# Attention: the row maxima's trip through HBM is issued on GpSimd's queue, between its splits of q and k

**Profiler page.** How to read it: one execution, slowest core, us unless ns; L and a number is a source line. 1 busy time by engine, 2 the same in 40 slices (tenths; PEclk the granted TensorE clock), 3 DMA queues, 4 the chain that set the end, 5 groups by cost and what they waited for, 6 DMA issues and landing times.

```text
span 4059.9 us, 93768 instructions
## 1 busy us (share of the span) xinstructions
PE 3765.0 (93%) x27888; PEld 2500.8 (62%) x27888; DVE 3040.9 (75%) x7991; ACT 2195.2 (54%) x4713; POOL 1542.1 (38%) x2997
## 2 busy tenths in 40 slices
PE   6999999799997999998999799999759999999997
PEld 4777777699884565557888555555433444444435
DVE  3777777688876888756888688887657888888848
ACT  3666666333323666663333166666524777777775
POOL 2344344364444555424444344443341112211105
PEclk8999999799997999988999799999976999999999
DMA  4111111122214444421122344444011111111101
GB/s 127 53 42 52 52 42 53 43 84 80 77 65 94 96 91 92 91 51 74 74 83 83 75 98 91 94 95 82 1 37 33 29 32 34 31 31 34 34 3 42
DMA packets 129906, 251.05 MB, mean 62 GB/s; under 512 B 25332, under 2 KB 105116, under 8 KB 105500
## 3 DMA queue, kind: packets, MB, share of 16 engines
q1 hardware_dynamic: 125380, 245.77, 23.1%
q10 hardware_dynamic: 4288, 2.24, 0.2%
HBM read 208.75 MB, written 39.19 MB: 61 GB/s over the span
## 4 chain that ended last, share of the span: by engine, by line
PE 56%; DMA 11%; DVE 4%; issue 4%; POOL 3%; SPq 1%; ACT 1%; DVEq 0%; POOLq 0%; ACTq 0%
PE bank L623 13%; PE bank L1110 11%; PE bank L1095 9%; DMA bounce_m<-arena 7%; PE bank L1078 7%; PE bank L634 6%; PE bank L1081 3%; DMA arena<-bounce_m 2%; PE bank L1155 2%; DVE arena L1275 1%; PE bank L1174 1%; DMA bounce<-arena 1%; SPq L1393 1%; PE bank L1143 1%; POOL ln_rstd L192 1%
## 5 line engine op out<-in xcount | busy, mean ns | idle before, releaser
L1205 ACT ACTIVATE arena<-bank 128x512 f32<-128x512 f32 x2048 | 1156.9, 596 | 633.5 <-PE bank L1095 606.0
L1277 DVE TENSOR_REDUCE arena<-bank 128x2 f32<-128x512 f32 x1024 | 682.9, 681 | 240.5 <-PE bank L1081 223.9
L1095 PE MATMUL bank<-arena 75*128 75x256 bf16 x4096 | 807.7, 280 | 37.4 <-DMA arena<-bounce_m 32.7
L1275 DVE TENSOR_REDUCE arena<-bank 128x1 f32<-128x512 f32 x1024 | 666.5, 685 | 176.5 <-PE bank L1078 167.3
L1110 PE MATMUL bank<-arena 128*32 128x256 f32 x8192 | 673.3, 401 | 3.3 <-ACT arena L1213 2.8
L623 PE MATMUL bank<-arena,w 128*128 128x256 f32 x2304 | 566.1, 386 | 5.3 <-POOL arena L802 3.3
L1095 PEld LDWEIGHTS bank<-arena 75*128 75x128 bf16 x4096 | 394.7, 100 | 255.1 <-ACT arena L1205 49.6
L192 POOL TENSOR_TENSOR ln_rstd<-ln_var,neg_half 128x2 f32<-128x2 f32 x256 | 179.4, 701 | 914.7 <-DVE ln_var L187 912.1
L677 ACT ACTIVATE arena<-bank 128x512 f32<-128x512 f32 (+1 forms) x320 | 177.9, 556 | 561.7 <-PE bank L623 529.5
L623 PEld LDWEIGHTS bank<-arena,w 128*128 128x128 f32 x2304 | 415.4, 191 | 61.3 <-issue 5.9
L1081 PE MATMUL bank<-arena 72*128 72x256 bf16 x2048 | 417.0, 290 | 30.1 <-DMA arena<-bounce 24.4
(11 more groups left out here) (155 smaller groups left out, 5769.3 us busy)
## 6 DMA issues: line engine op xcount, KB each, us to landing
arena<-bounce_s SPq DMA_DIRECT2D x64, 1024.0 KB, 4.6
arena<-bounce SPq DMA_DIRECT2D x288, 192.0 KB
arena<-bounce SPq DMA_DIRECT2D x576, 64.0 KB
arena<-bounce_f SPq DMA_DIRECT2D x32, 1024.0 KB, 4.6
bounce<-arena SPq DMA_DIRECT2D x160, 192.0 KB, 2.1
x_res<-L_attn_a_x SPq DMA_DIRECT2D x4, 1024.0 KB, 9.6
out<-x_res SPq DMA_DIRECT2D x32, 128.0 KB, 1.7
bounce_m<-arena SPq DMA_DIRECT2D x96, 24.0 KB, 7.7
```

Source lines behind the costliest of these rows:

```text
L1095: x = nc.tensor.matmul(bank[ST + (h * UH + m) % 2][:, t * T:(t + 1) * T], kk, qs[0:STACK + M_ROWS, u4, h, :], start=True, stop=True)
L1205: nc.scalar.activation(weights[:, w0:w0 + 2, :].rearrange("p t q -> p (t q)"), bank[ST + (h * UH + m) % 2][:, :], ACT.Exp).then_inc(exp_do ...
L1275: o = nc.vector.tensor_reduce(e.a_max[:, u, h * J + m:h * J + m + 1], src[:, :], X, ALU.max)
L1277: o = nc.vector.tensor_reduce(e.a_max[:, u, h * J:(h + 1) * J], src[:, :].rearrange("p (t k) -> p t k", k=T), X, ALU.max)
```

**Timings so far.**

- median of 3 runs: 4066.25 us (4047.16 to 4076.68)
- profiled execution: 4061.74 us, span 4059.9 us
- TensorE matmuls busy: 3765.0 us, 93% of the span
- GpSimd busy: 1542.1 us, 38%
- two attention stages without shared keys, a stretch of each (1260 to 1900, 2300 to 2800 us): TensorE 606.90 of 640 us, 474.93 of 500 us
- attention with shared keys (3400 to 3900 us): TensorE 495.87 of 500 us
- chain that ended last: `bounce_m<-arena` 7%, `arena<-bounce_m` 2%
- issue to landing of the transfers that touch `bounce_m`: 1.4 / 7.7 / 10.3 us (least, median, most)

**Task.**

```python
bs, seq_len, EMBED_DIM, NUM_HEADS = 32, 256, 128, 16
q = (x @ wq.T + bq).reshape(bs, seq_len, 16, 8).transpose(0, 2, 1, 3)
k = (x @ wk.T + bk).reshape(bs, seq_len, 16, 8).transpose(0, 2, 1, 3)
v = (x @ wv.T + bv).reshape(bs, seq_len, 16, 8).transpose(0, 2, 1, 3)
attn = softmax((q @ k.transpose(0, 1, 3, 2)) * 8 ** -0.5, axis=-1)
out = (attn @ v).transpose(0, 2, 1, 3).reshape(bs, seq_len, EMBED_DIM)
out = out @ wo.T + bo
```

**Change tried.** The write and the read of the maxima's rows leave SyncE's program and enter GpSimd's, behind its split of q and, in the two attentions that have one, ahead of its split of k. GpSimd itself waits for the rows to be copied and for the write to land. `alone` increments a semaphore that nothing waits on.

```diff
@@ pool
                     split(eng, e.a_qk[:, u, i, :], lambda c: e.a_part[:, u, i, c, :], lambda c: e.a_left[:, c, :], part, k * N_STEP, split_done)
+                if i == 0 and live(s + 1):
+                    b = s + 1
+                    eng.wait_ge(mrow_done, b + 1)
+                    after(eng, mstack, b * 16)
+                    alone(eng, e)
+                    nc.gpsimd.dma_start(e.bounce_m, e.a_mrow[0:MR, :]).then_inc(mwrote, 16)
+                    eng.wait_ge(mwrote, (b + 1) * 16)
+                    alone(eng, e)
+                    nc.gpsimd.dma_start(qs[STACK:STACK + M_ROWS, (par + 1) % 4, :, :].rearrange("c h t -> c (h t)"),
+                                        e.bounce_m.rearrange("(c g) q -> c (g q)", c=PIECES)).then_inc(mstack, 16)
@@ sp
-            if live(s + 1):
-                b = s + 1
-                eng.wait_ge(mrow_done, b + 1)
-                after(eng, mstack, b * 16)
-                eng.dma_start(e.bounce_m, e.a_mrow[0:MR, :]).then_inc(mwrote, 16)
-                eng.wait_ge(mwrote, (b + 1) * 16)
-                eng.dma_start(qs[STACK:STACK + M_ROWS, (par + 1) % 4, :, :].rearrange("c h t -> c (h t)"),
-                              e.bounce_m.rearrange("(c g) q -> c (g q)", c=PIECES)).then_inc(mstack, 16)
             if live(s + 4):
```

**Effect.** New time over old: 1.0913, so slower.

The changed kernel takes 4438.68 us (median of 4 runs, 4409.96 to 4458.48) against 4059.27 us for the kernel before in the same comparison: 1.0913 times as long, with a 95% interval of 1.0858 to 1.0968. Ratios here are taken over fast runs alone, against runs of the kernel before from the same comparison, so they are not the quotients of the medians. The prediction was 4055 us, in a range of 4020 to 4125 us. The profiled execution after, the fastest of the four, has a span of 4408.1 us, 348 us more than before.

What follows compares the result with a forecast made beforehand. TensorE was taken to set the pace, busy about 95% in two attentions and 99% in the third. Winning 32.7 us less some 20 us of new waits gave about 12 us off: 4055 us, range 4020 to 4125 us.

Steps and rivals of the forecast that it cites:

- The wait that could be won: TensorE's waits for the maxima's rows: 32.7 us in 34 waits, all the change can win there, 0.8% of the time.
- The landing of the write: Maxima's write on GpSimd's queue: issued at 1525.6, lands at 1528 to 1529, so the read lands 1 to 2 us earlier.
- The slack of two microseconds: Ahead of TensorE's transpose: about 2 us of slack, enough in the likely case for k's split starting 0.5 to 2 us later.
- The third attention has little traffic and should not move: Third attention: little traffic, so its time should not change.
- The way to the other side: Write lands 4 to 5 us after issue; TensorE waits 1 to 2 us in 64 steps; near 4140 us; over 1% slower: 0.28.
- the likely case: Whole kernel: 32.7 us of waits less some 20 us of new waits, about 12 us off, 4055 us.

**Why the prediction was wrong.**

**The main cause.** The kernel became 9.1% slower (4438.68 against 4059.27 us) because GpSimd, in program order, now waits for a transfer, and issues it at a place of its program that is late. In the rotary and the plain attention this closes a ring through the DMA engines, at 20.8 and 19.8 us a step against 17.8 and 17.0, 182 us in all. In the third it leaves TensorE waiting at the head of a step, and behind some of these waits its clock falls to the lower level for long stretches, together some 140 of the 177 us lost there; the rest is a longer first stretch at the low clock, for which the change isn't shown to be the cause.

**The wait that could be won: right as a bound.** TensorE waited 32.7 us for the maxima's rows before, and no more than that was to be had at that place. It waited 132.0 us after.

**The landing of the write: wrong, and with it everything that follows in the first two attentions.** The prediction let the write land 2.4 to 3.4 us after GpSimd's issue, on the ground that it no longer queued behind the twelve loads. It took about 6 us in the rotary attention: 0.65 us for the issue, and a standstill of 164.3 us in 31 steps, 5.3 us each; in the plain one it took 6.8 us. The loads were still moving, and another queue did not get the write past them: issued earlier, ahead of q's split, it took 8.6 us on the mean in the rotary attention, against 8.3 us on SyncE's queue before, and the two stages stayed at 641 and 626 us. The Trainium skill (Trainium Kernel Development and Optimization, Key Constraints) has it that transfers issued from SyncE, ScalarE and GpSimd run on the same 16 DMA engines, and that issuing from several saves only the issue time. The trace agrees on the first, and here not even issue time was saved: 0.65 and 0.52 us on GpSimd against 0.31 and 0.23 us on SyncE.

**The slack of two microseconds: wrong in kind.** The delay of k's split was set against the slack ahead of the next transpose, as if it were paid once in a step; the rows gave 3.6 us from the end of the maxima's split to the copy of the turned rows, and that 2 us of them are slack was an estimate that no row shows. In one step read after, the split starts 7.3 us behind the end of q's (1569.3 to 1576.63) where it stood 2.4 us behind it before, and the delay returns: k's pieces are written later, the loads start later, the next write of the maxima lands later still, until the turn is as long as the ring. In that turn it is 0.5 us for the issue of the read, 4.0 us for k's split, 2.4 us until k's pieces are written and 14.4 us from the first load's issue to the landing of the next write, about 21.3 us. Two runs show that the ring and not a price of GpSimd's queue sets these stages. With the write left as it is and the read alone given back to SyncE, so that GpSimd goes on at once, they took 587 and 556 us. With a third of the loads left out, and GpSimd waiting as in the changed kernel, they took 543 and 514 us, against 544 and 500 us for the kernel before with the same loads left out. That the low clock of these two stages (0.87 and 0.85 of full speed, after 0.94 and 0.92) was not the cause is shown by one run with extra matmuls in TensorE's waits: the clock rose to 0.92 in both and the stages took 672 and 636 us.

**"The third attention has little traffic and should not move": wrong, and the costliest miss.** The traffic was looked at, and not GpSimd's program. There the split of q comes behind an addition that waits for the normalised input at head 10 of 16, so that the trip starts shortly before the step's end. GpSimd's timeline after (start us, us; L1342 is the addition, L1361 and L1364 issue the write and the read, L1333 negates the next maxima):

```profile
3575.08 0.73 POOL L1342 TENSOR_TENSOR x_res<-x_res,xn 128x256 f32<-128x256 f32 x1 [8.69 <-DVE xn L200]
...
3578.96 0.64 POOL L1361 DMA_DIRECT2D bounce_m<-arena  x1 [0.17 <-issue]
3581.67 0.52 POOL L1364 DMA_DIRECT2D arena<-bounce_m  x1 [2.07 <-DMA bounce_m<-arena]
3583.62 0.21 POOL L1333 TENSOR_SCALAR arena<-arena 128x32 f32<-128x32 f32 x1 [1.43 <-DVE arena L1275]
```

GpSimd's 8.69 us of standing still ahead of the addition is where the trip could have gone. The last line already belongs to the next step, whose scores TensorE starts late. In the kernel before SyncE issued the write at 3425.71 us, 8 us ahead of the q split at 3433.51. TensorE's timeline in two of the waits (L1095 is the first matmul that needs the rows; in brackets the idle time before it):

```profile
3411.56 0.58 PE L1095 MATMUL bank<-arena 75*128 75x256 bf16 x2 [4.27 <-issue]
...
3668.87 0.38 PE L1095 MATMUL bank<-arena 75*128 75x256 bf16 x2 [1.27 <-issue]
```

Behind both the granted clock fell; the sum by stretches after the first (the clock is the third number from the end of a line):

```profile
3405.00:3411.00 6.00, 2.21 (x17) 1.01 (x17) 2.27 (x5) 1.42 (x3) 1.88 (x7) 1.00 0.37 74
3411.00:3413.00 2.00, 1.44 (x6) 0.84 (x7) 0.40 (x1) 0.60 (x1) 0.00 (x0) 0.55 0.51 78
...
3420.00:3480.00 60.00, 60.00 (x294) 22.43 (x296) 29.82 (x55) 26.40 (x48) 7.14 (x16) 0.50 0.06 15
```

The size fits, in three parts. The waits are 29 us: one of 9.2 us in the first steps and 19 of 19.9 us together. Behind three of them, of 4.27, 1.27 and 2.45 us, the clock stayed at the lower level for 75, 133 and 41 us. A stretch at half speed did 294 matmuls in 60 us, one at full speed before 883 in 100 us, so a microsecond at the low clock loses 0.44 us, 110 us in all. The third part is the entry: the attention starts at the low clock, before and after, and this first stretch was 83 us longer; less the 9.2 us wait in it, that is another 33 us.

```profile
3025.00:3134.00 109.00, 105.78 (x441) 34.81 (x445) 80.73 (x149) 37.50 (x70) 16.74 (x41) 0.55 0.11 29
...
3193.00:3385.00 192.00, 179.11 (x793) 62.00 (x794) 116.71 (x213) 69.16 (x127) 30.91 (x73) 0.53 0.10 26
```

The three make 172 of the 177 us, but the last is not shown to come from the change: with the trip moved ahead of the addition the first stretch took 183 us, without any wait for the rows. The other two parts went with that move: the waits were gone, the clock stayed at 1.00 from the entry on, and the stage took 909 us. With the trip left on SyncE's queue and only issued as late as in the changed kernel, where write to read took 1.8 in place of 2.7 us, it also took 909 us, with 8.7 us of waits and two short falls of the clock. So both were needed for the large loss, the late place and GpSimd's longer trip.

That the clock follows from the waits is read from the traces of all eight runs. Past the entry it fell 15 times, each time within about 2 us of the end of such a wait (0.94 to 4.27 us long), and in the three runs without these waits it didn't fall once. A wait doesn't always do it: one of 1.61 us at 4091 us left the clock of the changed kernel at 1.00. A run that was to fill the waits with matmuls left 12.8 us of them in this stage, at a clock of 0.79, so that the clock would stay up with every wait filled is not shown.

**The way to the other side: the right mechanism, too small.** The prediction's slower case let the write share the engines with the loads, land 4 to 5 us after its issue and push k's split, the maxima and the loads, at 1 to 2 us in each of 64 steps, 4140 us in all. The two stages lost 2.9 and 2.8 us a step. The sum of the likely case came out on the other side because the landing was taken at little more than its idle price; and neither case had the third attention's 177 us.

**What to carry to other kernels.**

Before a wait for a transfer is put into an engine's program, follow what that engine produces next: if it feeds the transfers that the awaited one must share the DMA engines with, the wait closes a ring whose length is the sum of all its links, and the step can't be shorter than that. Another queue changed who issued here, and not when the write landed beside the loads (8.6 us from its issue on GpSimd's queue, 8.3 us on SyncE's). And look at the engine's program order in every variant of a shared function: the one with the least traffic lost the most here, since its issue had moved behind a late wait of the step.

**What the runs showed of the hardware that was not expected.**

The transfers that GpSimd issued had a queue of their own in the profile (packets, MB, share of 16 engines):

```profile
q0 software_dynamic: 6144, 4.74, 0.4%
```

In the third attention a write of 24 KB was landed 2.7 us after its issue began (0.64 us of issue, 2.07 us of waiting), with no loads beside it, but with 192 KB of q's pieces that SyncE had issued 0.15 us earlier. The Trainium skill (DMA: Bandwidth & Descriptors, Anatomy of one DMA) gives such a transfer about 2.0 us and its bytes over 436 GB/s, an estimate of 2.06 us for 24 KB; the wait behind the issue agrees. With the trip moved ahead of the addition, where nothing was issued beside it, the wait was 1.75 us.

TensorE's clock fell to its lower level in the third attention behind a wait of 1.27 us at the head of a step (at 3669 us) and not behind one of 1.61 us (at 4091 us). Once down, it stayed there under work: behind the wait of 4.27 us it was at 0.50 through 60 us (3420 to 3480 us) in which TensorE was busy for 60 us. The kernels enter that attention at the low clock; its first stretch took 109 us before and 183 us in the run with the trip moved ahead of the addition (mean clocks of 0.55 and 0.53), where no wait of TensorE for the rows explains the difference. That alone is worth some 30 us of the whole time, and what sets it stays open.
